# One VectorE reduction in place of halving, row sums and copies for the gathered heads

### What is the reference?

```python
kv_scores, indices = _pk(x, Wq_pk, pk_keys)        # top 16 of 4,096, softmax
ind = indices + offsets[None, None, :, None]
k = jnp.einsum('bnhk,bnhkd->bnhd', kv_scores, keys_table[ind])
v = jnp.einsum('bnhk,bnhkd->bnhd', kv_scores, values_table[ind])
sim = jnp.einsum('bihd,bjhd->bhij', q, k)          # causal mask and softmax follow
out = jnp.einsum('bhij,bjhd->bhid', attn, v)
```

### What was edited?

For a gathered head, one `tensor_reduce` on VectorE (`fold_rows`) sums all sixteen weighted rows and writes the key into `k_nat` and the value into `vals`, which become two parts of one tile, `k_and_v`. The halving, TensorE's eight matmuls and ScalarE's two copies of such a head are gone; dense heads keep theirs. `k_nat` has four places instead of two. GpSimd fills a slot again once VectorE's sum is done, and TensorE's transpose of the keys waits for that sum.

```diff
-        vals = sb("vals", [P, TILES, HEADS, DIM])
-        k_nat = sb("k_nat", [P, 2, DIM])
+        k_and_v = sb("k_and_v", [P, 4 + TILES * HEADS, DIM])
+        k_nat = k_and_v[:, 0:4, :]
+        vals = k_and_v[:, 4:, :].rearrange("p (t h) d -> p t h d", h=HEADS)
...
                         if i >= SLOTS:
-                            pool.wait_ge(small_use.filled, small_use.after(("kv", *GATHERS[i - SLOTS])))
+                            pool.wait_ge(folded, i - SLOTS + 1)
...
-                else:
-                    nc.scalar.copy(vals[:, g % TILES, h, :], small[:, DIM:ROW])
-                    nc.scalar.copy(k_nat[:, h % 2, :], small[:, 0:DIM]).then_inc(small_use.drained, 1)
...
-                if k == 0 and g >= AHEAD:
+                if k == 0 and g >= AHEAD and dense_tile(g - AHEAD):
                     dve.wait_ge(small_use.drained, small_use.after(("kv", g - AHEAD, HEADS - 1)))
...
-            def halve(g, h):
+            def fold_rows(g, h):
                 at = slot(g, h)
...
-                nc.vector.tensor_tensor(rows[:, at, 0:FOLDED, :], rows[:, at, 0:FOLDED, :],
-                                        rows[:, at, FOLDED:TOP, :], ALU.add).then_inc(halved, 1)
+                if g % TILES == 0 and g:
+                    dve.wait_ge(small_use.filled, small_use.after(("o", g - 1, h // 2)))
+                if g or h > 3:
+                    dve.wait_ge(small_use.filled, small_use.after(("keys", *pair_at(4 * g + h // 2 - 2))))
+                k, v = h % 4, 4 + g % TILES * HEADS + h
+                nc.vector.tensor_reduce(k_and_v[:, k:v + 1:v - k, :],
+                                        rows[:, at, :, :].rearrange("p j (s d) -> p s d j", s=2), AX.X, ALU.add
+                                        ).then_inc(folded, 1)
...
-                pe.wait_ge(halved, GATHER_AT[g, h] + 1)
-                free_small(("kv", g, h))
-                for j in range(FOLDED):
-                    mm = nc.tensor.matmul(small[:, 0:ROW], ident[:], rows[:, slot(g, h), j, :], start=(j == 0),
-                                          stop=(j == FOLDED - 1))
-                mm.then_inc(small_use.filled, 1)
...
                             free_small(("keys", g, s))
-                            nc.tensor.transpose(small[:, 0:P], k_nat[:].rearrange("p h d -> p (h d)"), ident[:]
+                            for h in new:
+                                if not dense_head(g, h):
+                                    pe.wait_ge(folded, GATHER_AT[g, h] + 1)
+                            first = 2 * (s % 2)
+                            nc.tensor.transpose(small[:, 0:P],
+                                                k_nat[:, first:first + 2, :].rearrange("p h d -> p (h d)"), ident[:]
                                                 ).then_inc(small_use.filled, 1)
```

More of the change, by code:

```diff
@@ L44 @@
 TOP = 16
-FOLDED = TOP // 2
 KEYDIM = 32
@@ L287, in small_steps @@
             summing = g < ALL_TILES
-            out += [("kv", g, 2 * s), ("kv", g, 2 * s + 1), ("keys", g, s)] if summing else []
+            out += [("kv", g, h) for h in (2 * s, 2 * s + 1) if summing and dense_head(g, h)]
+            out += [("keys", g, s)] if summing else []
             out += [("o", *divmod(a[0] - 1, 4))] if a[0] else []
@@ L457, in program @@
         keys_s = rows_flat[0:KEYDIM, 5120:6144].rearrange("d (g k) -> d g k", k=KEYS)
-        x2_late = vals[:].rearrange("p t h d -> p (t h d)")[:, 0:64 * VARS].rearrange("p (t v) -> p t v", v=VARS)
+        x2_late = k_and_v[:, 4:4 + 64, :]
         def x_place(b, half):
@@ L514, in program @@
         weighted_odd = sem("weighted_odd")
-        halved = sem("halved")
+        folded = sem("folded")
         max_ready = sem("max_ready")
@@ L847, in row_copy @@
                 full_small(("kv", g, h))
[L848 to L852, removed]
-                else:
-                    nc.scalar.copy(vals[:, g % TILES, h, :], small[:, DIM:ROW])
-                    nc.scalar.copy(k_nat[:, h % 2, :], small[:, 0:DIM]).then_inc(small_use.drained, 1)
+                act.wait_ge(weight_ready, g + 1)
+                z = zinv[:, g % AHEAD, h:h + 1]
+                nc.scalar.mul(vals[:, g % TILES, h, :], small[:, DIM:ROW], z)
+                nc.scalar.mul(k_nat[:, h % 4, :], small[:, 0:DIM], z).then_inc(small_use.drained, 1)
             def step(at, periods):
@@ L871, in gap @@
                             weigh(g, new[0], weighted_even)
-                        elif i == 3:
+                        elif i == 3 and dense_head(g, new[0]):
                             row_copy(g, new[0])
@@ L875, in gap @@
                             weigh(g, new[1], weighted_odd)
-                        elif i == 6:
+                        elif i == 6 and dense_head(g, new[1]):
                             row_copy(g, new[1])
@@ L1403, in gap @@
                     elif i == 1 and summing and not dense_head(g, new[0]):
-                        halve(g, new[0])
+                        fold_rows(g, new[0])
                     elif i == 4 and summing and not dense_head(g, new[1]):
-                        halve(g, new[1])
+                        fold_rows(g, new[1])
                 for i, (ticks, dense, pieces, chores) in enumerate(periods):
@@ L1635, in row_sum @@
             def row_sum(g, h):
-                if dense_head(g, h):
-                    n, d = g // 3, DENSE_HEADS.index(h)
-                    pe.wait_ge(acc_copied, DENSE_UNITS.index((n, d)) + 1)
-                    free_small(("kv", g, h))
-                    nc.tensor.transpose(small[:, 0:ROW], acc_t[:, n % 2, d, g % 3 * P:(g % 3 + 1) * P], ident[:]
-                                        ).then_inc(small_use.filled, 1)
-                    return
-                pe.wait_ge(halved, GATHER_AT[g, h] + 1)
+                n, d = g // 3, DENSE_HEADS.index(h)
+                pe.wait_ge(acc_copied, DENSE_UNITS.index((n, d)) + 1)
                 free_small(("kv", g, h))
-                for j in range(FOLDED):
-                    mm = nc.tensor.matmul(small[:, 0:ROW], ident[:], rows[:, slot(g, h), j, :], start=(j == 0),
-                                          stop=(j == FOLDED - 1))
-                mm.then_inc(small_use.filled, 1)
+                nc.tensor.transpose(small[:, 0:ROW], acc_t[:, n % 2, d, g % 3 * P:(g % 3 + 1) * P], ident[:]
+                                    ).then_inc(small_use.filled, 1)
             def step(at, periods):
@@ L1665, in gap @@
                         elif i == 4:
[L1666 to L1669, removed]
+                            if at > 1:
+                                pe.wait_ge(small_use.drained, small_use.after(("o", *pair_at(at - 2))))
                             attend(tt, old[0])
@@ L1676, in gap @@
                     if summing:
-                        if i == 2:
+                        if i == 2 and dense_head(g, new[0]):
                             row_sum(g, new[0])
-                        elif i == 6:
+                        elif i == 6 and dense_head(g, new[1]):
                             row_sum(g, new[1])
```

### What does the profiler show before the change?

How to read it: one execution, slowest core, us unless ns; L and a number is a source line. 1 busy time by engine, 2 the same in 40 slices (tenths; PEclk the granted TensorE clock), 3 DMA queues, 4 the chain that set the end, 5 groups by cost and what they waited for, 6 DMA issues and landing times.

```text
span 5201.5 us, 65300 instructions
## 1 busy us (share of the span) xinstructions
PE 3462.9 (67%) x15800; PEld 2154.8 (41%) x15800; DVE 3573.9 (69%) x12857; ACT 2945.1 (57%) x7782; POOL 3741.7 (72%) x3654
## 2 busy tenths in 40 slices
PE   4244455567778857777778767777788566567656
PEld 2122233344445434444445434444455433344445
DVE  5697769987797697877887598777887655322111
ACT  4367536675575476675675476675675444444443
POOL 0277777777767677777777777777777777777774
PEclk6555565568878868879879868879879868778766
DMA  5244334442332343352343443342332222222111
GB/s 123 69 126 133 100 93 122 113 120 81 94 99 77 98 127 87 96 135 66 95 111 81 109 125 89 100 132 63 102 108 64 63 61 62 60 61 66 56 51 30
DMA packets 219533, 474.57 MB, mean 91 GB/s; under 512 B 76996, under 2 KB 89988, under 8 KB 218116
## 3 DMA queue, kind: packets, MB, share of 16 engines
q0 software_dynamic: 116736, 239.31, 16.7%
q1 hardware_dynamic: 102422, 231.08, 16.2%
HBM read 450.06 MB, written 20.05 MB: 90 GB/s over the span
## 4 chain that ended last, share of the span: by engine, by line
POOL 34%; DVE 20%; issue 18%; PE 16%; ACT 9%; DMA 2%; SPq 0%; DVEq 0%; POOLq 0%; ACTq 0%
POOL rows L692 34%; ACT rows L843 5%; PE small L1646 3%; PE acc L1542 2%; DVE wide L1069 2%; PE s_bank L1554 2%; PE wide L1614 2%; DVE hot_f L1281 1%; PE wide L1477 1%; PE wide L1492 1%; DVE e_ring L1116 1%; DVE arena L1079 1%; DVE wide L1051 1%; DVE hot_f L1271 1%; PE wide L1623 1%
## 5 line engine op out<-in xcount | busy, mean ns | idle before, releaser
L692 POOL DMA_INDIRECT rows<-in_tables,row_i x3648 | 3741.2, 1026 | 1401.5 <-issue 1398.7
L843 ACT ACTIVATE rows<-rows,weight 128x128 f32<-128x128 f32 x3648 | 1088.5, 389 | 347.0 <-DMA rows<-in_tables,row_i 346.7
L1646 PE MATMUL small<-rows,ident 128*128 128x128 f32 x3648 | 630.8, 345 | 100.1 <-DVE rows L1374 99.7
L1554 PE MATMUL s_bank<-turned_parts,select 128*128 128x384 bf16 x1920 | 482.4, 366 | 322.1 <-ACT e_ring L787 321.0
L1646 PEld LDWEIGHTS small<-rows,ident 128*128 128x128 f32 x3648 | 610.6, 260 | 134.4 <-issue 132.1
L1542 PE MATMUL acc<-e_ring,t_ring 128*128 128x384 f32 x1280 | 604.0, 557 | 10.6 <-issue 8.5
L1374 DVE TENSOR_TENSOR rows<-rows 128x1024 f32<-128x1024 f32 x228 | 278.5, 1222 | 432.6 <-ACT rows L843 426.4
L1623 PE MATMUL wide<-ident,prob 128*128 128x128 f32 x1440 | 272.9, 333 | 407.9 <-ACT prob L829 407.3
L1116 DVE SCALAR_TENSOR_TENSOR e_ring<-m_bank,e_ring 128x384 f32<-128x384 f32 x640 | 353.2, 552 | 249.1 <-ACT e_ring L787 110.3
L1614 PE MATMUL wide<-k_t,q_t 64*128 64x512 f32 (+3 forms) x960 | 462.5, 601 | 64.2 <-issue 54.3
L1554 PEld LDWEIGHTS s_bank<-turned_parts,select 128*128 128x128 bf16 x1920 | 190.6, 106 | 690.1 <-issue 610.2
(11 more groups left out here) (186 smaller groups left out, 5705.3 us busy)
## 6 DMA issues: line engine op xcount, KB each, us to landing
arena<-bc_rows SPq DMA_DIRECT2D x192, 384.0 KB
c_ring<-bc_rows SPq DMA_DIRECT2D x192, 384.0 KB
rows<-in_tables,row_i POOLq DMA_INDIRECT x3648
t_ring<-in_dense_tables SPq DMA_DIRECT2D x160, 256.0 KB
bc_rows<-bc_f SPq DMA_DIRECT2D x48, 384.0 KB
arena<-in_x SPq DMA_DIRECT2D x11, 1024.0 KB, 8.9
arena<-in_x SPq DMA_DIRECT2D x3, 896.0 KB, 12.5
out<-out_s SPq DMA_DIRECT2D x36, 32.0 KB
```

The lines of the kernel that those rows point to most:

```text
L692: nc.gpsimd.indirect_dma_start(rows[:, i % SLOTS, j, :], None, tables, bass.IndirectOffsetOnAxis(ap=row_i[:, g % AHEAD, at:at + 1], axis=0 ...
L843: last = nc.scalar.mul(rows[:, at, j, :], rows[:, at, j, :], weight[:, g % AHEAD, h, j:j + 1])
L1554: mm = nc.tensor.matmul(s_bank[:, 0:CH], select[:, c, :], turned_parts[:, n % 2, d, i, :], start=(i == 0), stop=(i == 2))
L1646: mm = nc.tensor.matmul(small[:, 0:ROW], ident[:], rows[:, slot(g, h), j, :], start=(j == 0), stop=(j == FOLDED - 1))
```

### What were the times without the change?

| | before |
|---|---|
| median of three runs | 5,206.11 us |
| the profiled execution's own time | 5,203.29 us |
| its span in the profile | 5,201.5 us |
| TensorE matmul busy | 3,462.9 us (67%) |
| TensorE weight load busy | 2,154.8 us (41%) |
| VectorE busy | 3,573.9 us (69%) |
| ScalarE busy | 2,945.1 us (57%) |
| GpSimd busy | 3,741.7 us (72%) |
| chain that ended last, by engine | GpSimd 34%, VectorE 20%, issue 18%, TensorE 16%, ScalarE 9%, DMA 2% |

### Did it help?

The kernel now needs 4.2% more time.

The changed kernel takes 5,422.18 us (median of four runs, 5,413.42 to 5,432.06) against 5,204.73 us before (a fourth run, of 5,203.34 us, has joined the three): a ratio of 1.042, 95% interval 1.0402 to 1.0439. It is 4.2% slower.

A forecast was written before the change was run, and what follows sets the result against it. GpSimd's stream of gathers was taken to pace the kernel. Shorter gathers would give 170 us, of which 110 to 120 us would remain after waits for slots, giving 5,088 us, between 5,020 and 5,185 us.

The forecast's parts named there:

- the length of the sum: On VectorE, per gathered head: summing 2,048 elements in place of 1,024 takes about 2.3 us, 1.1 us more, 245 us in all.
- the strongest way to the other side: The sum's strided read on VectorE runs at half pace, 4.5 us; VectorE becomes the pacer, time near 5,330 us; slower: 0.12.
- what the sum would give back: In the full stretches, VectorE about 90% busy makes gathers wait for slots; 110 to 120 of the 170 us remain.
- The gain: On GpSimd, gathers no longer held up by VectorE's halving: about 0.75 us a head, 170 us over 228 heads.
- TensorE off the path: Removed TensorE work, 630.8 us of row sums, lies off the path that sets the end, apart from a few microseconds.

### Why was the prediction wrong?

The forecast was 5,088 us, between 5,020 and 5,185 us; the kernel takes 5,422 us. Direction and size were both missed. The prediction expected shorter gathers to give 170 us, because the VectorE halving that is removed holds them up, and a sum of 2.3 us on VectorE to take 50 to 60 of these back.

**What the outcome comes from.** The main cause is the strided read of the new sum. It takes sixteen numbers that lie 512 bytes apart for each result, and lasts 3.63 us. With as many numbers, 2,048, read next to each other it lasted 2.28 us, and the kernel took 5,193.9 us, the time before (ratio 1.0003, 0.9985 to 1.0021). So all of the measured loss of 217 us hangs on the order of reading. The longer sum reaches the end of the kernel through the slots: GpSimd starts a head's gathers only when a sum has freed a slot, and its waits beyond the 0.30 us gap that follows every gather are 438 us, where they were 95 before the change and are 202 with the numbers next to each other. The Trainium skill's page "SBUF — State Buffer" (note on cachelines, section "Door 1: The DMA port swizzle") has a line of 16 bytes and a penalty for each access that crosses to a new one. Each read 512 bytes on does so, and this case agrees with it in kind: 3.63 us / 2,048 = 1.77 ns a number against 2.28 us / 2,048 = 1.11.

**The step that failed: the length of the sum.** The prediction took it as 2.3 us, from another VectorE reduction, the row maximum of the attention, with 1.36 us for 1,152 numbers. That one reads neighbouring numbers out of PSUM, and for neighbouring numbers in SBUF the price came out: 2.28 us. The new sum reads otherwise and takes 3.63 us. The prediction named the strided read as the strongest way to the other side, but gave 0.12 to all ways to a slower kernel; and the time that it gave for a sum of 4.5 us, 5,330 us, was too low, for a sum of 3.63 us already brought 5,422.

**The second step that failed: what the sum would give back.** At a sum of 2.3 us, 110 to 120 us of the gain were to be left. At 2.28 us nothing was left, so the forecast would have missed its range even with the length of the sum right. The gathers' waits for slots rose from 95 us to 202 and ate nearly all of the 118 us that shorter gathers gave. VectorE's busy share was foreseen well (about 90% in the full stretches; from 3,000 to 3,600 us it was 524 of 600 us), but not what it costs in waits. Each further microsecond on VectorE was dearer than the one before it: from a sum of 1.25 us (only five of the sixteen rows) to 2.28 us, 236 us of VectorE in all, the kernel lost 81 us; from 2.28 to 3.63 us, 308 us in all, it lost some 220. (The mean granted clock fell too, from 0.691 over 0.688 to 0.666; its part in this wasn't separated.) A busy share under 100% wasn't room: in the changed kernel VectorE leads the chain of waits with 33% at 76% busy, since TensorE and ScalarE wait for what stands behind the sum in its program order (TensorE's waits for VectorE's masking of the dense heads are 314 us before the change, and 382, 459 and 603 us with sums of 1.25, 2.28 and 3.63 us).

**The gain: right mechanism, too large.** That gathers are held up beside the halving, and not beside the sum, was right. The gathers are busy 3,623 to 3,631 us in the four kernels with a sum in its place, and 3,741 and 3,749 us in the two with the halving. From 3,741 to 3,623 that is 118 us, 0.52 us a head, not 0.75 and 170 us. The price had been read from the last stretch, and it doesn't hold elsewhere: taken gather by gather, as the time above 0.94 us of those that overlap a halving, a halving cost 0.73 us in the last stretch (from 4,800 us) and 0.52 from 1,200 to 4,700 us. Nor was the reason for that choice right, that VectorE does almost nothing but halvings there: they are 22 of its 66.6 us. In the changed kernel the gathers are still 194 us longer than 0.94 us each would make; 187 us of this fall to gathers that overlap no sum. With the sum of five rows, about as short as the halving (1.25 and 1.22 us), the kernel took 5,112.9 us (ratio 0.9833, 0.9816 to 0.9851). So the gain is real where VectorE pays nothing for it. The Trainium skill says on the page "SBUF — State Buffer", section "Who interferes with whom", that a VectorE instruction with two inputs in SBUF contends with a GpSimd instruction that reads SBUF, and that a `tensor_reduce` never does. (A gather takes its row numbers from `row_i`, a tile in SBUF.) The traces agree: 1.89 us for a gather beside the halving near the end, 0.94 us for three beside one of the sums; over the run the means are 1.29 and 0.95 us.

**TensorE off the path: true before, not after.** The prediction put the removed work of TensorE at nothing but a few microseconds, as lying off the path that sets the end. With seven of eight matmuls of each row sum left out of the kernel before, the mean granted clock fell from 0.761 to 0.694, and the time stayed (5,205.1 us, ratio 1.0009, 0.9998 to 1.0019). In the changed kernel it isn't so. With as many matmuls put back as the change had taken, to no use but their running, the clock rose from 0.666 to 0.756, a dense head's matmul fell from 642 to 567 ns, and the time fell from 5,422 to 5,374 us (ratio 1.042 to 1.0344). Taking work away from TensorE therefore cost some 40 to 48 us, net of the time those matmuls take, once GpSimd's gathers no longer set the pace (14% of the chain that ended last, against 34% before). That it is the clock through which the matmuls act is the likely reading; no run moved the clock alone.

**What stays open.** The gathers wait for sums that end late: 410 of the 438 us of waits end 0.79 to 0.80 us behind one. How much of the lateness is the sum's own length and how much is what the other engines lose in the same steps wasn't separated; a kernel with a fifth slot, or with the rows laid out so that the real sum reads neighbouring numbers, wasn't tried.

### What carries over to other kernels?

Before a reduction is moved to VectorE, look at how far apart the numbers that it reads in sequence lie, and take its price from a row that reads in the same way: a length worked out from a contiguous reduction was short by 1.35 us in 3.63 here. A change that relieves the pacing engine wins only while the engine that takes the work over doesn't become the pacer; judge that by what stands behind it in program order, not by the busy share that is left. Work that is off the critical path in one kernel can be on it in the next, so a test that changes nothing before the change should be made after it too.

### What did the runs show of the hardware?

The reduction's length depends on how its numbers lie. 2,048 float32 numbers from SBUF took 2.28 us read one after the other and 3.63 us read 512 bytes apart; 640 of them at that stride took 1.25 us. That is (3.63 - 1.25) / 1,408 = 1.69 ns for each further number at the stride, against some 1.05 for the row maximum in PSUM (1.36 us for 1,152 numbers, 0.55 for 384: 0.81 / 768). Other strides weren't measured.

An indirect gather of 0.94 us was stretched to 1.89 us beside a VectorE addition of two SBUF operands that ran for 1.23 us; three beside a reduction of 3.57 us took 0.94 us each.

TensorE's mean granted clock went down in every kernel that had the row sums or most of them taken away, from 0.761 to between 0.666 and 0.694; with unused matmuls in the old places it stood at 0.756.
